# A clipped recurrence on one core: four row groups of spreads at once, three spread buffers, and a packed read-out

**Profiler page.** How to read it: one execution, slowest core, us unless ns; L and a number is a source line. 1 busy time by engine, 2 the same in 40 slices (tenths; PEclk the granted TensorE clock), 3 DMA queues, 4 the chain that set the end, 5 groups by cost and what they waited for, 6 DMA issues and landing times. The chain is left out here.

```text
span 3993.2 us, 63716 instructions
## 1 busy us (share of the span) xinstructions
PE 3737.8 (94%) x22068; PEld 2291.3 (57%) x22068; DVE 3026.1 (76%) x3176; ACT 1334.5 (33%) x2014; POOL 1896.0 (47%) x1446
## 2 busy tenths in 40 slices
PE   8999769999998789999999999988999859999999
PEld 6777523433333567777777777766777613433334
DVE  4776679999997677777777777744666679999997
ACT  3555411111111444344434444323555501111111
POOL 2655635555554124444444444342555735555554
PEclk9999859999999799999999999999999959999999
DMA  3666755565653323222322222223666765565563
GB/s 121 236 240 246 286 200 169 183 194 173 187 187 120 112 90 128 78 80 79 107 88 91 80 80 80 67 78 121 227 238 245 275 223 169 175 193 179 183 194 112
DMA packets 272125, 630.18 MB, mean 158 GB/s; under 512 B 33216, under 2 KB 35904, under 8 KB 271840
## 3 DMA queue, kind: packets, MB, share of 16 engines
q1 hardware_dynamic: 264816, 615.49, 46.3%
q10 hardware_dynamic: 7104, 11.93, 0.8%
HBM read 390.87 MB, written 241.70 MB: 158 GB/s over the span
## 5 line engine op out<-in xcount | busy, mean ns | idle before, releaser
L1164 DVE CUSTOM_DVE_ANT_0 l0r_g<-l0r_g,l0r_pv,l0r_cf 128x1024 f32<-128x1024 f32 x512 | 674.1, 1339 | 70.4 <-PE l0r_pv L964 46.7
L1164 DVE CUSTOM_DVE_ANT_0 l3r_g<-l3r_g,l3r_pv,l3r_cf 128x1024 f32<-128x1024 f32 x512 | 673.9, 1339 | 68.3 <-PE l3r_pv L964 43.6
L102 PE MATMUL l1h_ps_p<-l1h_xh,l1c_wh 128*128 128x512 f32 x768 | 322.6, 420 | 5.7 <-issue 3.5
L104 PE MATMUL l1h_ps_p<-l1h_xl,l1c_wh 128*128 128x512 f32 x768 | 308.2, 401 | 0.0
L103 PE MATMUL l1h_ps_p<-l1h_xh,l1c_wl 128*128 128x512 f32 x768 | 305.4, 398 | 0.0
L2152 POOL TENSOR_TENSOR l1h_st<-l1h_veps 128x1 f32<-128x1 f32 x64 | 35.4, 554 | 565.5 <-DVE l1h_veps L2010 565.5
L964 PE MATMUL l3r_pv<-l3r_x,l3r_wv 32*128 32x512 f32 x1024 | 260.4, 507 | 25.0 <-POOL l3r_wv L884 17.4
L964 PEld LDWEIGHTS l0r_pv<-l0r_x,l0r_wv 32*128 32x128 f32 x1024 | 97.2, 187 | 324.7 <-issue 205.0
L964 PEld LDWEIGHTS l3r_pv<-l3r_x,l3r_wv 32*128 32x128 f32 x1024 | 96.5, 186 | 324.7 <-issue 191.8
L964 PE MATMUL l0r_pv<-l0r_x,l0r_wv 32*128 32x512 f32 x1024 | 261.7, 510 | 22.5 <-POOL l0r_wv L884 16.4
L976 PE MATMUL l0r_py<-l0r_g,l0r_cd 128*32 128x512 f32 x2048 | 281.7, 624 | 0.0
(11 more groups left out here) (386 smaller groups left out, 9046.9 us busy)
## 6 DMA issues: line engine op xcount, KB each, us to landing
l0r_x<-xhl_s SPq DMA_DIRECT2D x128, 512.0 KB, 11.4
l3r_x<-xhl_s SPq DMA_DIRECT2D x128, 512.0 KB, 11.6
xhl_s<-l0a_xo SPq DMA_DIRECT2D x116, 512.0 KB, 4.6
xhl_s<-l3a_xo SPq DMA_DIRECT2D x116, 512.0 KB, 4.6
gate_s<-l0a_gate SPq DMA_DIRECT2D x64, 256.0 KB, 2.5
l0r_dx<-dx_s SPq DMA_DIRECT2D x32, 512.0 KB, 13.2
l0r_gate<-gate_s SPq DMA_DIRECT2D x32, 512.0 KB, 13.9
l0r_crow<-feed_s SPq DMA_DIRECT2D x64, 256.0 KB
```

The lines of the kernel that those rows point to most:

```text
L102: pe.matmul(out, wh, xh, start=first, stop=False)
L104: return pe.matmul(out, wh, xl, start=False, stop=last)
L1164: dve._custom_dve(bass.dve_ops.TENSOR_ADD_SAT, out=g[:, t, j, :], in0=g[:, (t - 1) % TS, j, :], in1=pv[j % 2][:, :], s0=cf[:, q, t, 0, j:j ...
```

**Starting point.**

- time, median of 3 runs: 4001.2 us (3997.7 to 4002.3)
- span of the profiled execution: 3993.2 us
- TensorE matmul busy: 3737.8 us (94%)
- VectorE busy: 3026.1 us (76%)
- ScalarE busy: 1334.5 us (33%)
- GpSimd busy: 1896.0 us (47%)
- VectorE update of layer 0, 512 instructions: 674.1 us busy, mean 1339 ns; idle before them 70.4 us, 46.7 of it until a spread
- the same of layer 3: 673.9 us busy, mean 1339 ns; idle 68.3 us, 43.6 of it until a spread
- ScalarE eviction of 128x512 from PSUM: 597 ns
- GpSimd on 128x1024 and on 128x512: 2384 and 1286 ns

**Reference program.**

```python
def _L0_cond_ref(x, t_emb, W_in, W_conv, b_conv, ln_g, ln_b, W_xproj, W_dt, b_dt, A_log, D, W_out):
    xr, gate = jnp.split(x @ W_in.T, 2, axis=-1)
    xr = xr + t_emb[:, None, :]
    xc = jax.lax.conv_general_dilated(...) + b_conv[None, :, None]      # depthwise, 4 taps
    xc = jax.nn.silu(xc).transpose(0, 2, 1)
    ...                                                                  # xn = layer norm of xc
    Bm, Cm, dt = jnp.split(xn @ W_xproj.T, 3, axis=-1)
    dt = jnp.tanh(dt @ W_dt.T + b_dt) * 0.01
    Ad = 1.0 + dt * -jnp.tanh(A_log)
    Bd = Bm * jnp.minimum(jnp.linalg.norm(xn, axis=-1, keepdims=True), 1.0)
    h0 = jnp.zeros((xn.shape[0], d_state, d_inner), xn.dtype)

    def step(h, inputs):
        ad, bd, xt, ct = inputs
        h = jnp.clip(h * ad[:, :, None] + bd[:, :, None] * xt[:, None, :], -10.0, 10.0)
        yt = jnp.einsum('bd,bdh->bh', ct, h)
        return (h, yt)
    _, ys = jax.lax.scan(step, h0, (Ad.transpose(1, 0, 2), Bd.transpose(1, 0, 2), xn.transpose(1, 0, 2), Cm.transpose(1, 0, 2)))
    y = ys.transpose(1, 0, 2) + D * xn
    return y * jax.nn.silu(gate) @ W_out.T
...
x = x + _L0_cond_ref(x, cond, ...)      # recurrence layer
x = x + _L1_cond_ref(x, ...)            # attention, 16 heads
x = x + _L2_cond_ref(x, ...)            # attention, 16 heads
x = x + _L3_cond_ref(x, cond, ...)      # recurrence layer
```

**Modification.** The recurrence's loop is rewritten. The four spreads of two groups go to four row groups in one run, into two of three spread buffers, where each spread before had a run of its own. The read-out of two steps is packed into one bank of 512 columns: both halves of the width are rows of it, which a sliding window over zero-padded weights (`cd`) selects. So the read-out of a step is one run of eight matmuls, and evictions and gating work on 128x512, twice a block. The transposes and the output product share one bank (`pzo`); a block has eight fillers, one behind each run of spreads: three of eight output matmuls, four read-outs, and one with eight transposes and an eviction between their halves. The weights of the output matmuls are now columns two apart. The loop body holds six blocks instead of two, and the scratch tensors of the gate and the skip term are laid out by half blocks. The recurrence's arithmetic and the amount of matmul work are the same.

```diff
+PAIR = 2
+ROOM = 2 * GB + 1
+ROUND = 6
+HEAD = 4
...
+def rounds(eng, body):
+
+    for k in range(HEAD):
+        body(Turn(0, k))
+    with eng.Fori(0, (NBLK - 2 * HEAD) // ROUND) as i:
+        for r in range(ROUND):
+            body(Turn(i, HEAD + r))
+    for k in range(NBLK - HEAD, NBLK):
+        body(Turn(0, k))
...
-        ymask = ph.sb("ymask", [P, TS, TS * GB])
+        ymask = ph.sb("ymask", [P, GB])
...
-        cf = ph.sb("cf", [P, 2, TS, 3, GJ])
-        cd = ph.sb("cd", [P, 2, TS, GJ, TS * GB])
-        dx = ph.sb("dx", [P, 2, DI])
-        gate = ph.sb("gate", [P, 2, DI])
-        y = ph.sb("y", [P, DI])
-        zt = ph.sb("zt", [P, KI, P])
-        zh = ph.sb("zh", [P, KI, P], F32R)
-        zl = ph.sb("zl", [P, KI, P], F32R)
+        cf = ph.sb("cf", [P, 2, 3, TS, GJ])
+        cd = ph.sb("cd", [P, 2, TS, GJ, ROOM + TS * GB])
+        dx = ph.sb("dx", [P, 2, PAIR, HALF])
+        gate = ph.sb("gate", [P, 2, PAIR, HALF])
+        y = ph.sb("y", [P, PAIR, HALF])
+        zt = ph.sb("zt", [P, KD * GJ, PAIR, TS * GB])
+        zh = ph.sb("zh", [P, KD * GJ, PAIR, TS * GB], F32R)
+        zl = ph.sb("zl", [P, KD * GJ, PAIR, TS * GB], F32R)
...
-        pv = [ph.ps(f"pv{k}", DI) for k in range(2)]
-        py = ph.ps("py", DI)
-        pz = ph.ps("pz")
-        po = ph.ps("po")
+        pv = [ph.ps(f"pv{k}", DI) for k in range(3)]
+        py = ph.ps("py")
+        pzo = ph.ps("pzo")
...
+        z_cols = [z.rearrange("p (c j) m (i h) -> p c h (j m i)", c=KD, h=2) for z in (zh, zl)]
+        TERMS = [(e, 0, wo) for e in range(KI) for wo in range(2)] + [(e, 1, 0) for e in range(KI)]
+        dx_v = dram["dx"].rearrange("(k m) j t b (h d) -> k (j t b h) m d", m=PAIR, h=2)
+        gate_v = dram["gate"].rearrange("(k m) j t b (h d) -> k (j t b h) m d", m=PAIR, h=2)
...
+            pool.memset(cd[:, :, :, :, :], 0.0).then_inc(zeroed, 1)
...
             def readers(k, q):
                 pool.wait_ge(cfc, k + 1)
                 at_least(pool, ymm, TS * (k - 1))
-                for t in range(TS):
-                    shape = [P, GJ, JW]
-                    pool.tensor_tensor(cd[:, q, t, :, :], ymask[:, t, :].unsqueeze(1).to_broadcast(shape),
-                                       cf[:, q, t, 2, :].unsqueeze(2).to_broadcast(shape), ALU.mult).then_inc(cdm, 1)
-
-            def gating(k, q, uses):
-                pool.wait_ge(yev, k + 1)
+                shape = [P, TS * GJ, GB]
+                pool.tensor_tensor(cd[:, q, :, :, ROOM:ROOM + 2 * GB].rearrange("p t j (b h) -> p (t j) b h", h=2)[:, :, :, 0],
+                                   ymask[:, :].unsqueeze(1).to_broadcast(shape),
+                                   cf[:, q, 2, :, :].rearrange("p t j -> p (t j)").unsqueeze(2).to_broadcast(shape),
+                                   ALU.mult).then_inc(cdm, 1)
+
+            def gating(k, q, m, uses):
+                n = PAIR * k + m
+                pool.wait_ge(yev, n + 1)
                 pool.wait_ge(dx_ld[q], 16 * uses)
-                pool.tensor_tensor(y[:, :], y[:, :], dx[:, q, :], ALU.add).then_inc(ydx, 1)
-                pool.wait_ge(ydx, k + 1)
+                pool.tensor_tensor(y[:, m, :], y[:, m, :], dx[:, q, m, :], ALU.add).then_inc(ydx, 1)
+                pool.wait_ge(ydx, n + 1)
                 pool.wait_ge(g_ld[q], 16 * uses)
-                pool.tensor_tensor(y[:, :], y[:, :], gate[:, q, :], ALU.mult).then_inc(zed, 1)
-
-            def low(k, part):
-                pool.wait_ge(z_hi, 2 * k + part + 1)
-                c = slice(part * GJ, (part + 1) * GJ)
-                pool.tensor_tensor(zl[:, c, :], zt[:, c, :], zh[:, c, :].bitcast(F32), ALU.subtract).then_inc(z_lo, 1)
+                pool.tensor_tensor(y[:, m, :], y[:, m, :], gate[:, q, m, :], ALU.mult).then_inc(zed, 1)
+
...
-            def spread(s, t, q, j):
-                n = GJ * s + j
-                at_least(pe, gup, n + 3)
+            def spread(k, t, p):
+                n = TS * t + 2 * p
+                pe.wait_ge(gup, k.count(GJ * TS, n + 3))
+                for a in range(2):
+                    for h in range(2):
+                        r = slice((h * 2 + a) * 32, (h * 2 + a + 1) * 32)
+                        last = pe.matmul(pv[(k.off + t + 2 * p + a) % 3][:, h * HALF:(h + 1) * HALF], wv[r, k.parity(), 2 * t + p, :],
+                                         x[r, k.parity(), t, p, :], start=True, stop=True)
+                    last.then_inc(bmm, 1)
+
+            def read_out(k, t):
+                if not k.inside():
+                    return
+                pe.wait_ge(gup, k.count(GJ * TS, GJ * (t + 2)))
+                if t == 0:
+                    pe.wait_ge(cdm, k.count(1, 1))
+                if t % 2 == 0:
+                    at_least(pe, yev, k.count(PAIR, t // 2))
                 for h in range(2):
-                    r = slice((h * 2 + j // 2) * 32, (h * 2 + j // 2 + 1) * 32)
-                    last = pe.matmul(pv[j % 2][:, h * HALF:(h + 1) * HALF], wv[r, q, 2 * t + j % 2, :], x[r, q, t, j % 2, :],
-                                     start=True, stop=True)
-                last.then_inc(bmm, 1)
-
-            def read_out(k, t, q, h):
-                s = TS * k + t
-                if h == 0:
-                    pe.wait_ge(gup, GJ * (s + 2))
-                    pe.wait_ge(cdm, s + 1)
-                    if t == 0:
-                        at_least(pe, yev, k)
-                for j in range(GJ):
-                    last = pe.matmul(py[j * JW:(j + 1) * JW, h * HALF:(h + 1) * HALF], cd[:, q, t, j, :],
-                                     g[:, t, j, h * HALF:(h + 1) * HALF], start=t == 0, stop=t == TS - 1)
-                if h == 1:
-                    last.then_inc(ymm, 1)
-
-            def turn(k, part):
-                if part == 0:
-                    pe.wait_ge(zed, k + 1)
-                at_least(pe, z_ev, 2 * k + part)
-                for c in range(GJ):
-                    last = pe.transpose(pz[:, c * P:(c + 1) * P], y[:, (part * GJ + c) * P:(part * GJ + c + 1) * P], ident[:, :])
+                    at = ROOM - (t % 2 * 2 * GB + h)
+                    for j in range(GJ):
+                        last = pe.matmul(py[j * JW:(j + 1) * JW, :], cd[:, k.parity(), t, j, at:at + JW],
+                                         g[:, t, j, h * HALF:(h + 1) * HALF], start=t % 2 == 0 and h == 0, stop=t % 2 == 1 and h == 1)
+                last.then_inc(ymm, 1)
+
+            def turn(k, m, bank):
+                for c in range(KD):
+                    last = pe.transpose(bank[:, c * P:(c + 1) * P], y[:, m, c * P:(c + 1) * P], ident[:, :])
                 last.then_inc(z_mm, 1)
 
...
+            def turns(k):
+                if not k.inside():
+                    return
+                pe.wait_ge(zed, k.count(PAIR, 1))
+                at_least(pe, o_ev, k.count())
+                turn(k, 0, pzo)
+                pe.wait_ge(zed, k.count(PAIR, 2))
+                pe.wait_ge(z_ev, k.count(PAIR, 1))
+                turn(k, 1, pzo)
+
+            def mix(k, run, bank):
+                if not k.inside():
+                    return
+                if run == 0:
+                    pe.wait_ge(w_lo, KI)
+                    pe.wait_ge(z_hi, k.count(PAIR, 2))
+                if run == 2:
+                    pe.wait_ge(z_lo, k.count(PAIR, 2))
+                for m in range(8 * run, 8 * run + 8):
+                    e, low, wo = TERMS[m]
+                    last = pe.matmul(bank, z_cols[low][:, e % KD, e // KD, :], (woh, wol)[wo][:, e, :],
+                                     start=m == 0, stop=m == 3 * KI - 1)
+                if run == 2:
+                    last.then_inc(o_mm, 1)
+
+            def after(k, s):
+                if s == 0:
+                    mix(k.plus(-2), 1, pzo[:, :])
+                elif s == 1:
+                    read_out(k.plus(-1), 3)
+                elif s == 2:
+                    mix(k.plus(-2), 2, pzo[:, :])
+                elif s == 4:
+                    turns(k.plus(-1))
+                elif s == 6:
+                    mix(k.plus(-1), 0, pzo[:, :])
                 else:
...
-            def mix(k, slot):
-                if slot == 0:
-                    at_least(pe, o_ev, k)
-                    pe.wait_ge(w_lo, KI)
-                    pe.wait_ge(z_lo, 2 * k + 1)
-                if slot == 3:
-                    pe.wait_ge(z_lo, 2 * k + 2)
-                for m in range(4 * slot, 4 * slot + 4):
-                    c, term = m // 3, m % 3
-                    last = pe.matmul(po[:, :], (zh, zl, zh)[term][:, c, :], (woh, woh, wol)[term][:, c, :],
-                                     start=m == 0, stop=m == 3 * KI - 1)
-                if slot == len(MIX) - 1:
-                    last.then_inc(o_mm, 1)
-
-            def between(k, t, j, first, q):
-                if (t, j) == (0, 0):
-                    if not first:
-                        turn(k - 2, 1)
-                elif (t, j) == (3, 2):
```

(204 more changed lines are left out.)

47 lines of the change are left out of this document (14 added, 33 removed).

**Predicted.** TensorE bounds the recurrence at 22.9 us a block; afterwards VectorE does at 21.3. Counting 1.5 us over about 30 blocks in each of two layers gives 90 us, 4001 to 3911; predicted 3912 us, range 3888 to 3955.

**After the run.** New time over old: 0.9601, so faster.

The kernel after takes 3841.2 us (median of 4 runs, 3835.4 to 3847.9) against 4001.8 us before (4 runs, 3997.7 to 4005.7). The ratio is 0.9601, with a 95% interval of 0.9588 to 0.9615: 160.6 us faster, where 89 had been forecast and 3888 was the low end of the range. The ratios of the experiments leave out one execution, the 3983.0 us of the kernel with fewer output matmuls, which was in a slower state of the chip. The kernel before was run again beside them: 3997.9 us (9 runs), and beside the last of them 4004.1 us (7 runs), so differences between single kernels hold to some 5 us.

The account below looks back on a forecast made before the run.

Parts of the forecast that it names:

- TensorE set the pace before: Recurrence: TensorE needed 2.98 us for two updates that need only 2.66 on VectorE, in six of a block's eight turns.
- VectorE's floor of 1.33 us an update: Recurrence: eight undisturbed updates take 10.64 us, 1.33 each, so 16 make 21.3 us a block, the new pace.
- the 60 blocks that were counted: Recurrence: about 30 steady blocks in each of two layers, each 1.5 us shorter, 90 us in all.
- The block before was counted at 22.9 us: Recurrence before: TensorE's eight turns make 22.9 us a block, as 733.3 us over 32 blocks is.
- lateness that did not remain: Recurrence: of 1.6 us saved a block only 1.5 was counted, as some lateness would remain.
- four spreads in four row groups take about 0.5 us: Spreads of two updates, sent into four row groups at once: an estimated 0.5 us for the four.
- TensorE's saving on spreads comes from the row groups: Spreads on TensorE: four at once in four row groups take 0.5 us, against 0.85 for two pairs.
- a run of spreads and its filler fit under two updates of VectorE: Recurrence: every slot of four spreads and one full filler is near 2.5 us, under 2.66.
- a third buffer lets VectorE run on while spreads are late: Spread buffers: a third one lets VectorE absorb 0.4 us of lateness.
- The other side, two pairs at 0.86 us and slow strided weights: Spreads and mix matmuls: slots of 3.0 us, 24 us a block, kernel about 4070 us; chance of slower 0.08.

**Why the prediction was wrong, though most of its mechanism was right.**

The main cause of the 160 us: TensorE set the pace before, at 22.75 us a block of 16 updates, and the change brought its work under the 20.04 us that VectorE needs, mainly because TensorE now changes between kinds of matmuls half as often. The parts, by kernels that are the one after with something taken away:

| kernel | time, us | block, us |
|---|---|---|
| before | 4001.8 | 22.75 |
| after, but with each run of spreads and each filler split in halves that alternate | 4023.3 | 23.19 |
| after, but with both pairs of a run in the same two row groups | 3901.9 | 20.92 |
| after | 3841.2 | 20.04 |
| after, without the loop | 3822.3 | 20.04 |

Taken in this order, whole runs bring 121 us, the four row groups another 61, and all else that the change does costs about 20. In that rest are the third buffer, the packed read-out, the bank shared by transposes and output product, and the longer loop; they were not taken apart. The row groups free more of TensorE than they bring: of about 1.8 us a block only 0.88 count, as VectorE then sets the pace.

- **That TensorE set the pace before: right.** With three quarters of the output matmuls taken out of the kernel before, and nothing else changed, the updates started every 1.252 us where TensorE's clock was granted in full, instead of every 1.42.
- **VectorE's floor of 1.33 us an update: wrong, and this is the step that failed.** The prediction divided a row of eight updates that lasted 10.64 us by eight and called it undisturbed. Four updates of the kernel before that did run undisturbed took 5.10 us; one lasts 1.34, so they start every 1.253 us. The updates overlap by 0.09 us in the profile, and three of the seven pitches in the row of eight were about 0.18 us longer, as they waited for TensorE. So the floor is 20.04 us a block, not 21.3. The 1.3 us a block that lie between, over the 60 blocks that were counted, are 76 us, and the forecast missed by 71. That the two are so close is partly luck, as smaller terms of both signs lie between them. The block before was counted at 22.9 us, the average with the slow first blocks, where a steady one takes 22.75 (9 us too hopeful), and the return of the loop was left out (19 us, too hopeful as well). On the other side 0.1 us a block was taken off for lateness that did not remain (6), two more blocks gained (5), and the end behind the last update became 7 us shorter. The Trainium skill ("Perfetto Trace Analysis", "Summary: the profiler window per engine type") says that the profiled time of a VectorE instruction reaches to the acknowledged write. The trace agrees: the next update starts 1.25 us behind one that is shown for 1.34.
- **That four spreads in four row groups take about 0.5 us: right, measured 0.43**, as long as two take. The Trainium skill ("TensorE: Matmul & The Clock Gate", "Measured speedup vs the span model") has matmuls in different row tiles run side by side for some 4 ns more each. The trace agrees: four are shown for 0.51 us, two for 0.50.
- **That TensorE's saving on spreads comes from the row groups: wrong in its parts.** The prediction took a second pair at 0.43 us for all cases. Right behind the first, on the same row groups, it costs 0.23: the other 0.20 us is paid each time TensorE comes to spreads from something else. Merging the pairs saves 8 x 0.20 = 1.6 us a block with no overlap at all, and the overlap 8 x 0.23 = 1.8 more. Fillers gain likewise: a read-out takes 1.85 us whole and 2 x 1.00 in halves, eight output matmuls 2.06 against 2 x 1.13. The prediction had 2.0 and 1.95 for the whole ones.
- **That a run of spreads and its filler fit under two updates of VectorE: right, but the limit is 2.51 us and not 2.66.** TensorE's parts sum to 19.0 us in a block, against 20.04. The transposes with the eviction between them take 1.99 us, as estimated, 0.8 more than two runs of four took before (2 x 0.59, 812.39 to 812.98 us in that trace).
- **That a third buffer lets VectorE run on while spreads are late: right in its direction.** With two buffers and runs of four the kernel took 4292.6 us, the updates pausing 0.7 us or more after every second one. The 0.4 us of lateness that the buffer was to absorb was not measured.
- **The other side, two pairs at 0.86 us and slow strided weights: neither happened.** Two pairs in the same row groups take 0.66 us, and output matmuls with weights two columns apart still start every 0.23 us.
- **Left out: the loop.** At each return of the six-block loop VectorE stands still about 2 us in layer 0, and in layer 3 TensorE for over 3, with VectorE behind it; with the blocks written out, the kernel takes 3822.3 us, 19 less.

**What to carry to other kernels.**

Take an engine's floor from the starts of instructions that waited for nothing, not from a duration and not from a row that merges waits. When TensorE alternates between kinds of small matmuls, price each run as a fixed part and a part for each matmul (here 0.20 us and 0.23 us a pair), and lengthen the runs first; a further buffer is what makes a longer run possible, and with runs and fillers in halves it brought nothing here. Once another engine sets the pace, look for what stops that engine or the one that feeds it, here the return of a long loop.

**What the runs showed of the hardware that was not expected.**

- A change of the kind of matmul costs TensorE about 0.20 us before a run of spreads, and 0.15 to 0.20 us before a second half of a filler. The weight loads (PEld) of the kernel before suggest a reason: the first output matmul of a filler starts together with the load of its own weights and is shown for 0.50 us; the load for the second starts 0.23 us ahead of it, while the first runs, and the second is shown for 0.39. No run tried this reason.

```profile
803.46 0.19 PEld L1008 LDWEIGHTS l0r_po<-l0r_woh,l0r_zh 128*128 128x128 f32 x1 [0.24 <-issue]
803.46 0.50 PE L1008 MATMUL l0r_po<-l0r_woh,l0r_zh 128*128 128x512 f32 x1
803.57 0.19 PEld L1008 LDWEIGHTS l0r_po<-l0r_woh,l0r_zl 128*128 128x128 f32 x1
803.80 0.39 PE L1008 MATMUL l0r_po<-l0r_woh,l0r_zl 128*128 128x512 f32 x1
```

- The return of a loop over six blocks stopped VectorE for about 2 us in layer 0 and TensorE for 3.25 to 3.50 us in layer 3, where the return over two blocks, in the kernel before, shows no pause of that size in its steady part. Why was not tried. The Trainium skill ("Advanced Engine Details and Errata", "ISA Cache") gives an engine's instructions a cache of 32 KB (128 KB on TensorE) with two lines of 256 instructions; no run here shows whether the long body outgrows it.
- With less for TensorE to do in the kernel before (18 of 24 output matmuls a block left out) its granted clock was 0.50 in four stretches of 34 to 72 us of the recurrence, that is 1.2 instead of 2.4 GHz, and updates then came every 2 us (15 in 30 us). TensorE had been busy 57.10 of 60 us (600 to 660 us) before the first of them, but right before or at the start of each of the four it had stood still for 1.65 to 2.35 us, until GpSimd had gated the rows for its transposes. Of three more pauses of 1.63 to 2.28 us one was followed by 7 us at 0.50 and two by no fall. In the kernel after, which needs 19.0 of 20.04 us a block, the mean over layer 0 was 0.98. So taking work off TensorE cost more in these stretches than it gave, though not over the whole: that kernel took 3952.2 us, where blocks of 20.04 us throughout would have made it about 3845 (an estimate).

```profile
663.21 1.11 PE L986 MATMUL l0r_pz<-l0r_ident,l0r_y 128*128 128x128 f32 x4 [2.35 <-POOL l0r_y L906]
```
